# Second attention's front reordered, its slot reset spread over eight units, and idle transposes in four waits

## What was changed

The reset of the slots is cut into eight pieces of four experts each, issued in the first eight units of the second attention, and the second dispatch waits for them all. On TensorE the projections 5 to 7 and the second batch's values move in between the first row scores, and the first batch's values ahead of them; VectorE's remainders and ScalarE's parts follow that order, and the stores of the second batch's first half are issued behind the load of unit 3. The padding of two stacks moves ahead of the projections on ScalarE and GpSimd. A new function issues transposes of the identity into a bank that nobody reads: 14 ahead of the router's transposes, 14 ahead of the first attention's first scores, 20 ahead of each expert stage (behind the last scatter), 16 ahead of the second attention's first transposes.

```diff
@@ -392,8 +392,10 @@
...
-            for s in range(2):
-                sp.dma_start(slots[:, :, s, D:], bc(empty[:, s, D:], [P, NE, ROW - D], 1)).then_inc(S["init_rows"], 16)
+            def clear_slots(lo, hi):
+                for s in range(2):
+                    sp.dma_start(slots[:, lo:hi, s, D:], bc(empty[:, s, D:], [P, hi - lo, ROW - D], 1)).then_inc(S["init_rows"], 16)
...
@@ -410,8 +412,8 @@
...
             max_rows(0, 0)
+            load_unit(3)
             store_half(1, 1, 0)
-            load_unit(3)
             max_rows(1, 1)
...
@@ -423,6 +425,8 @@
...
                 max_rows(u + 2, (u + 2) % 4)
+                if u < 8:
+                    clear_slots(4 * u, 4 * u + 4)
                 if u < PIECES:
...
@@ -456,6 +460,12 @@
...
+            def keep_busy(n, bank):
+                for _ in range(n):
+                    nc.tensor.transpose(PS[:, bank, 0:P], ident[:, :], ident[:, :])
...
@@ -565,6 +575,7 @@
...
                 ff_add(1, 0)
+                keep_busy(14, 1)
                 ln_transposes(3, 0)
...
@@ -633,6 +644,7 @@
...
                         pe.wait_ge(S["a0_v"], T)
+                        keep_busy(14, 4)
                     if pair >= 3:
...
@@ -812,6 +824,9 @@
...
                 pe.wait_ge(S["s_y"], T * (n + 1))
+                for r in range(2):
+                    pe.wait_ge(S[f"g_scatter{r}"], (n + 1) * 4 * TOPK * 16)
+                keep_busy(20, 3)
                 turn_x(0, 0, 0, True)
...
@@ -825,12 +840,14 @@
...
             def attn1():
+                pe.wait_ge(S["y_sum"], 1)
+                keep_busy(16, 4)
                 ln_transposes(4, 0)
                 pe.wait_ge(S["attn1_in"], 16)
-                for r in range(8):
+                def project(r):
                     b, half, x = r // 4, r // 2 % 2, r % 2
-                    if r == 4:
-                        ln_transposes(4, 1)
                     xt_wait(LN_TURN[4], b, 1)
...
@@ -955,17 +972,23 @@
...
                 for r in range(4):
+                    project(r)
+                ln_transposes(4, 1)
+                for t in range(TB):
+                    project_v(t)
+                project(4)
+                for r in range(4):
                     xt_wait(LN_TURN[4], r // 2, r % 2)
...
                     row_scores(z)
-                    if 8 <= z < 16 and z % 2:
-                        project_v((z - 9) // 2)
-                    if z == 19:
+                    if z in (1, 3, 5):
+                        project(5 + z // 2)
+                    elif 7 <= z < 15 and z % 2:
+                        project_v(TB + (z - 7) // 2)
+                    elif z == 19:
                         pe.wait_ge(S["sp_rest"], T + 8)
                         turn_maxima(0)
-                    if z >= 20 and z % 2 == 0:
-                        project_v(4 + (z - 20) // 2)
                 pe.wait_ge(S["a1_v"], T)
...
@@ -1347,8 +1370,11 @@
...
-                for r in range(8):
+                def rest1(r):
                     rest(T + r, r % 2, PS[:, 6 + r % 2:7 + r % 2, :], PT[r // 4][0][:, qk_part(r), :], 1)
+                for r in range(5):
+                    rest1(r)
...
@@ -1454,6 +1480,8 @@
...
                     maximum(z)
+                    if z in (3, 5, 7):
+                        rest1(5 + (z - 3) // 2)
                 for u in range(UNITS):
...
@@ -1716,29 +1744,22 @@
...
                 last.then_inc(S["stack_pad01"], 1)
-                deviation(4, 0)
-                evacuate_xt(LN_TURN[4], 0)
-                deviation(4, 1)
-                def mid_part(r):
-                    split_mid(T + r, r % 2, PT[r // 4][1][:, qk_part(r), :], 1)
-                for r in range(9):
-                    if r == 4:
-                        evacuate_xt(LN_TURN[4], 1)
-                    if r == 2:
-                        mid_part(1)
-                    if r < 8:
-                        act.wait_ge(S["sp_psum"], T + r + 1)
-                        split_high(T + r, PT[r // 4][0][:, qk_part(r), :], PS[:, 6 + r % 2:7 + r % 2, :])
-                    if r and r != 2:
-                        mid_part(r - 1)
+                for k in range(2):
+                    act.wait_ge(S[f"y_added{k}"], 16 * NE)
                 for r in (2, 3):
...
-                act_fn(lam[:, 4:5], one[:, 0:1], ACT.Exp)
+                deviation(4, 0)
+                evacuate_xt(LN_TURN[4], 0)
+                deviation(4, 1)
+                def high_part(r):
+                    act.wait_ge(S["sp_psum"], T + r + 1)
+                    split_high(T + r, PT[r // 4][0][:, qk_part(r), :], PS[:, 6 + r % 2:7 + r % 2, :])
+                def mid_part(r):
+                    split_mid(T + r, r % 2, PT[r // 4][1][:, qk_part(r), :], 1)
...
@@ -1799,11 +1820,25 @@
...
+                high_part(0)
+                high_part(1)
+                mid_part(0)
+                mid_part(1)
+                high_part(2)
+                high_part(3)
+                mid_part(2)
+                evacuate_xt(LN_TURN[4], 1)
+                mid_part(3)
                 for t in range(TB):
                     copy_v(t)
-                max_rows(0)
+                for r in range(4, 8):
+                    high_part(r)
+                    mid_part(r)
+                act_fn(lam[:, 4:5], one[:, 0:1], ACT.Exp)
                 for t in range(TB, T):
                     copy_v(t)
+                max_rows(0)
                 for u in range(UNITS):
...
@@ -1871,7 +1906,7 @@
...
             def dispatch(n):
-                pool.wait_ge(S["init_rows"], 128 + 32 * n)
+                pool.wait_ge(S["init_rows"], 128 + 256 * n)
...
@@ -1908,6 +1943,7 @@
...
                     pool.wait_ge(S[f"y_added{k}"], 16 * NE)
+                ch.link(p.memset(stack_mem[64:96, 4096:8192], 0.0))
                 for r in range(8):
...
@@ -1944,8 +1980,6 @@
...
-                pool.wait_ge(S["sp_parts"], T + 8)
-                ch.link(p.memset(stack_mem[64:96, 4096:8192], 0.0))
                 split_maxima(0)
...
```

## The program it belongs to

```python
x = x + 0.5 * _L0_ffn_ref(_layernorm(x), ...)
x = x + _L0_attn_ref(_layernorm(x), ...)
x = x + 0.5 * _L0_ffn_ref(_layernorm(x), ...)
x = x + 0.5 * _L1_ffn_ref(_layernorm(x), ...)   # experts, first time
x = x + _L1_attn_ref(_layernorm(x), ...)        # second attention
x = x + 0.5 * _L1_ffn_ref(_layernorm(x), ...)   # experts, second time
# _L1_attn_ref
p1 = softmax(einsum('bthd,bshd->bhts', q1, k1) * scaling)
p2 = softmax(einsum('bthd,bshd->bhts', q2, k2) * scaling)
attn = einsum('bhts,bshe->bthe', p1, v) - lambda_full * einsum('bhts,bshe->bthe', p2, v)
attn = attn * rsqrt(mean(attn * attn) + EPS) * subln_weight * (1.0 - LAMBDA_INIT)
return attn.reshape(B, T, H * 2 * hd) @ Wo.T
```

## Baseline

| what | value |
|---|---|
| median time (3 runs) | 973.69 us (973.14 to 974.5) |
| profiled execution, its time and its span | 971.44 us, 969.6 us |
| TensorE busy | 798.9 us, 82% |
| VectorE, ScalarE, GpSimd busy | 505.2, 454.5, 405.9 us |
| row maxima on VectorE (L1359) | 256 times, mean 682 ns |
| slot reset (L396), issue to landing | 26.6 us |
| TensorE busy from 430 to 440, 440 to 450, 450 to 460 us | 0.00, 1.97, 9.52 us |
| granted clock in the same three stretches | 0.55, 0.50, 0.76 |
| granted clock from 180 to 190 us, from 265 to 270 us | 0.59, 0.50 |

### Profiler output for the unedited kernel

One profiled execution on the slowest core, in us unless ns is written; L12 is line 12 of the kernel. 1 busy time (PEld: TensorE's weight loads), 2 busy tenths in 40 slices (PEclk: granted clock), 3 DMA queues, 4 the chain that ended last, 5 costly groups with the idle time before them and its releaser, 6 DMA issues.

```text
span 969.6 us, 14009 instructions
## 1 busy us (share of the span) xinstructions
PE 798.9 (82%) x4064; PEld 471.2 (49%) x4064; DVE 505.2 (52%) x1308; ACT 454.5 (47%) x915; POOL 405.9 (42%) x494
## 2 busy tenths in 40 slices
PE   6854678767699999964699999988975879999991
PEld 4531225545467777752243333232233547777770
DVE  5896797552123333314488898878744123333321
ACT  3256785331134444453457777757743114444440
POOL 0263100067536666660411222212275606666663
PEclk9985999788899999986799999999997989999995
DMA  8936778123567777759844333210122357777766
GB/s 263 314 112 168 207 188 364 70 96 135 164 162 152 144 144 149 151 80 125 153 104 100 76 83 69 60 24 22 32 103 87 138 167 141 147 147 152 150 112 161
DMA packets 108202, 131.30 MB, mean 135 GB/s; under 512 B 19256, under 2 KB 97016, under 8 KB 107256
## 3 DMA queue, kind: packets, MB, share of 16 engines
q1 hardware_dynamic: 85112, 99.69, 37.7%
q0 software_dynamic: 23040, 31.00, 19.5%
HBM read 74.23 MB, written 56.21 MB: 135 GB/s over the span
## 4 chain that ended last, share of the span: by engine, by line
PE 49%; issue 12%; DMA 11%; DVE 10%; POOL 8%; ACT 6%; SPq 3%; POOLq 1%; ACTq 0%; DVEq 0%
PE PS L773 9%; PE PS L798 6%; PE PS L870 6%; PE PS L886 6%; PE PS L944 6%; POOL xbuf L1881 4%; DMA y1b<-stack_mem,meta_i 4%; DMA y0b<-stack_mem,meta_i 3%; PE PS L761 2%; PE PS L456 2%; PE PS L545 2%; SPq L317 2%; DMA parts<-W 2%; PE PS L720 2%; PE PS L785 2%
## 5 line engine op out<-in xcount | busy, mean ns | idle before, releaser
L1359 DVE TENSOR_REDUCE nm<-PS 128x1 f32<-128x512 f32 x256 | 161.9, 682 | 36.4 <-PE PS L870 35.8
L773 PE MATMUL PS<-W,stack_mem 128*128 (+1 forms) x512 | 176.7, 469 | 3.4 <-DVE stack_mem L1310 3.4
L1795 ACT ACTIVATE e_mem<-PS 128x512 f32<-128x512 f32 x256 | 139.1, 600 | 56.1 <-PE PS L944 55.5
L1327 DVE TENSOR_TENSOR e_mem<-e_mem,PS 128x176 f32<-128x176 f32 x128 | 43.2, 337 | 218.8 <-ACT e_mem L1695 189.2
L1881 POOL DMA_INDIRECT xbuf<-W,idx x96 | 94.9, 989 | 89.9 <-issue 82.1
L798 PE MATMUL PS<-stack_mem,e_mem 88*128 88x256 f32 x512 | 121.3, 379 | 2.1 <-ACT e_mem L1675 2.1
L773 PEld LDWEIGHTS PS<-W,stack_mem 128*128 128x128 f32 x512 | 94.0, 194 | 37.0 <-DVE stack_mem L1310 4.7
L870 PE MATMUL PS<-stack_mem 96*128 96x512 bf16 x256 | 99.3, 395 | 13.3 <-DMA stack_mem<-parts 6.1
L1685 ACT ACTIVATE stack_mem<-PS,meta_w 128x256 f32<-128x256 f32 x128 | 53.7, 470 | 117.5 <-PE PS L798 117.5
L944 PE MATMUL PS<-stack_mem 99*128 99x512 bf16 x256 | 97.1, 385 | 3.0 <-ACT e_mem L1795 2.4
L798 PEld LDWEIGHTS PS<-stack_mem,e_mem 88*128 88x128 f32 x512 | 92.2, 190 | 13.1 <-ACT e_mem L1675 2.6
(11 more groups left out here) (208 smaller groups left out, 1277.2 us busy)
## 6 DMA issues: line engine op xcount, KB each, us to landing
stack_mem<-xbuf SPq DMA_DIRECT2D x64, 289.0 KB, 3.7
stack_mem<-w_dram SPq DMA_DIRECT2D x64, 176.0 KB
xbuf<-empty SPq DMA_DIRECT2D x2, 4624.0 KB, 26.6
parts<-W SPq DMA_DIRECT2D x64, 128.0 KB
W<-w_dram SPq DMA_DIRECT2D x2, 3136.0 KB, 24.2
stack_mem<-parts SPq DMA_DIRECT2D x32, 192.0 KB
stack_mem<-parts SPq DMA_DIRECT2D x64, 96.0 KB
W<-w_dram SPq DMA_DIRECT2D x1, 3584.0 KB, 12.5
```

The source lines that it names most:

```text
L773: last = mm(PS[:, 2 + 2 * (k % 2) + s, 0:2 * INTER], XBT[k % 2][:, c, s * P:(s + 1) * P], W13[:, bass.ds(e * (C * 2 * INTER) + c * 2 * INT ...
L1327: v.tensor_tensor(GE[k % 2][s], HE[k % 2][s], PS[:, 2 + 2 * (k % 2) + s, INTER:2 * INTER], ALU.mult)\
L1359: v.tensor_reduce(nm[:, w % 2, x // MU, x % MU:x % MU + 1], PS[:, row_bank(z), :], AX_X, ALU.max, negate=True).then_inc(S["u1_maxed"], 1)
L1795: act_fn(E[j % 2][:, m, :], PS[:, y % 3, :], ACT.Exp, scale=SCALE1).then_inc(S["u1_exp"], 1)
```

## Forecast, written ahead of the run

The prediction took a serial chain at the second attention's start as the bound. Its terms, 7 us there, 2.5 at the router and 2.4 at the expert starts, sum to about 12 us, giving 962.0 us (955.0 to 969.0).

## On the chip

New time over old: 0.9885, so faster.

| | before | after |
|---|---|---|
| median time | 973.41 us (971.32 to 974.5, 4 runs) | 961.71 us (959.68 to 965.04, 4 runs) |
| profiled execution, its time and span | 971.44, 969.6 us | 962.54, 960.7 us |
| TensorE busy | 798.9 us | 808.4 us |
| mean granted clock | 0.921 | 0.928 |

The ratio is 0.9885, with a 95% interval of 0.9862 to 0.9908: 11.2 us faster (9.0 to 13.4).

A forecast was written before the change was run, and what follows sets the result against it.

The forecast's parts named there:

- a serial chain bounds the front and not an engine: Where the second attention starts: a serial chain sets the pace, not an engine at its limit.
- the reset takes 26.6 us to land: Slot reset issued in front of the second attention's stores and loads: claimed to take 26.6 us to land.
- stores and their issues gain about 5 us: Start of the second attention: with the reset gone, stores and their issues become about 5 us shorter.
- the earlier clock gives the first projections about 2 us: Second attention's first projections: the clock raised earlier saves about 2 us or a little more.
- 28 maxima then rule and the stretch grows from 20.3 to about 21 us: Second attention, first row scores to first exponent scores: 28 maxima at 682 ns plus three remainders of about 0.7 us.
- the front gains 7 us and nothing is given back: Second attention's start: first exponent scores come 7 us earlier, near 488.5 us, and nothing behind them waits for batch 1.
- the eight pieces of the reset cost nothing in their units: Second attention's units: each of the eight reset pieces has a unit to itself and was given no cost.
- idle transposes ahead of the router give 2.5 us: TensorE ahead of the router's normalised rows: kept at 2.4 GHz, the stretch gives about 2.5 us.
- the first attention's transposes give nothing: First attention: nothing was counted for the idle transposes there.
- the two expert starts give 1.2 us each: Two expert starts: 2.2 us possible each, counted as 1.2 us because the transposes eat part of it.
- the transposes start at half clock and outlast the wait: Expert starts: twenty transposes last about 5 us; the rival had three waits outlasted by 2 us each; slower 0.06.

## Review

### Why the prediction was right, and where it was wrong

The main cause of the gain is the slot reset. As one block it stood in SyncE's queue ahead of the stores that the second attention's front waits for. With the reset cut into pieces and nothing else changed, the kernel took 963.7 us against 972.84 (ratio 0.9924, 0.9894 to 0.9954); with it put back in one block and all the rest of the change kept, 974.33 us, slower than before. Whether its place in the queue held the stores or the load that its short rows put on the DMA engines is not shown: no run issued it from another queue.

- That a serial chain bounds the front and not an engine: right. TensorE waited for the stack of stored parts, and the load of that stack came 27.49 us after the reset's issue in the kernel before, 29.04 us with the block put back into the changed kernel, and 29.74 us with the idle transposes alone. The reset was the gate.
- That the reset takes 26.6 us to land: a wrong row. That row, which stands in the table of the kernel before too, is the fill of whole slots at the program's start (two DMAs of 4,624 KB); the reset is two DMAs of 528 KB and lands in 20.6 us. The step it supported held nevertheless.
- That stores and their issues gain about 5 us: mis-sized. From the first store to the stack's load it went from 14.72 to 7.89 us, 6.83 us. The first store's issue had been held for 5.40 us and took 0.57, and the last one's landing went from 5.35 to 2.33 us. The Trainium skill, page "DMA: Bandwidth & Descriptors", section "Two DMAs through the same engine are not ordered", says that descriptors within one queue of one engine start in order. The trace is in line with it, though what it shows is the issue: with the block put back, a store issued 10.7 us behind the reset on SyncE was held there for 8.95 us. The Trainium skill, same page "DMA: Bandwidth & Descriptors", section "Specifications", puts the least transfer for line rate at 512 bytes. The trace fits: the reset's rows have 132 bytes (33 words), and at a DMA share of 1.70 only 47 GB/s were moved. No run here varied the length of a row.
- That the earlier clock gives the first projections about 2 us: right, 2.09 us to the first store. It counts only without the reset: with the idle transposes alone the store was asked for 2.2 us sooner and the stack came no sooner.
- That 28 maxima then rule and the stretch grows from 20.3 to about 21 us: 21.06 us measured, but the path was another. In the chain that ended last the maxima hold only the final 7.4 us; ahead of them stand the three moved projections (5.2 us) and ScalarE's table load (1.28 us), which the change puts between the values of the two batches. The sum came out because a maximum took about 0.62 us and not 0.682, while VectorE waited 2.9 us for row scores. The time also holds only at full clock; without the idle transposes it was 22.76 us. The old order with the reset in pieces takes 20.11 us without idle transposes and 19.76 us with them.
- That the front gains 7 us and nothing is given back: the front gained 8.1 us, and 1.6 us went back behind it (from the first exponent score to the end, 474.0 us before and 475.6 after). 1.1 us of that lies in the sixteen units (217.88 and 218.95 us up to the shared expert's first matmuls), whose first one began at a granted clock of 0.50.
- That the eight pieces of the reset cost nothing in their units: right. With the pieces alone the sixteen units took 218.05 us, 217.88 before.
- That idle transposes ahead of the router give 2.5 us: this step failed. 2.41 us of idling were left behind them, the granted clock fell to 0.50 by 186 us, and the small layer's next sixteen matmuls began at 193.59 us in place of 193.15. That the first attention's transposes give nothing was right: the matmuls ahead of the router began at 171.31 us in place of 171.09.
- That the two expert starts give 1.2 us each: near in sum only. From its first transposes of tokens to the four matmuls behind its first eight, the first start became 2.9 us shorter (eight matmuls in 2.63 us in place of 5.06), the second 0.3 us (4.33 us in place of 4.19, and the next four 8.87 us earlier where the start was 8.57 us earlier). Of the 2.9 us up to 0.9 may be chance of the profile: in the two other kernels without idle transposes those eight matmuls took 4.69 and 4.21 us. That the transposes start at half clock and outlast the wait was not what happened: all twenty took 2.37 us at full clock, and at the second start TensorE idled 0.97 us after them.

The forecast of 962.0 us beside a measured 961.71 us is thus better than its steps, and partly luck: the router's 2.5 us did not come, the front brought 1.1 us more than its term, and in the two profiled executions, from which the steps are read, the gain is 8.9 us where the terms add up to about 12. What the title of the change puts first among TensorE's work, the second batch's projections behind the first row scores, earned nothing. In all three pairs of kernels that differ in the order of the work, the old order was no slower: 961.16 against 962.9 us with the pieces and the idle transposes (their intervals overlap), 963.7 against 969.35 us with the pieces and no idle transposes, 970.23 against 974.33 us with the reset in one block and idle transposes. Behind the front the kernels of the first pair differ by 3.8 us (471.8 to 475.6 us from the first exponent score to the end). 1.1 us of that lies in the units, and another 1.1 us in sixteen matmuls of the layer behind them (4.44 and 5.57 us, at a granted clock of 0.72 and 0.50). These took 5.64 us in the old order with the idle transposes alone, so the order is not shown to be their cause, and the rest stays open.

### What to carry to other kernels

Before a chain of store and load is reordered, look at what stands ahead of it in the same DMA queue: a long list of short rows that is needed only much later can go behind the chain, in pieces, which by itself gave 7.4 us here (4.5 to 10.3) where the whole change gave 11.2. No run moved it without cutting it, so how much of this the cutting does is not shown. A store whose issue takes 5.40 us where its neighbours take 0.6 is the sign of it. Work that is moved to fill one wait leaves another one empty; ask what clock the engine then has in both places.

### What the runs showed of the hardware that I had not expected

The sooner the stores came behind the reset, the longer their issue was held: 5.40 us for a store asked for 12.77 us after the reset's issue, 8.95 us after 10.66 us, 9.52 us after 10.55 us, and in all three kernels the stack's load came within 2.3 us of the same distance from the reset.

How long TensorE idled behind the twenty transposes ahead of an expert stage went with the clock of the matmuls that followed. Five traces with idle transposes have ten such starts. In the five where it idled 0.83 us or less, the stage's first eight matmuls took 2.63 us; in the five where it idled 0.93 to 1.41 us, they took 4.12 to 4.33 us, though the transposes themselves had run at full clock. In the kernel before, without transposes, the same eight took 5.06 and 4.19 us. No run varied that idle time alone.
